# Scaling the next tile's scores before the result of the present tile in the draining steps of the last pass

## The diff under test

In steps that are `early`, VectorE does the score multiplication of the next step's tile right before `result`, where before it came at the top of the next step. The step that follows an early one leaves it out. The operations, their number and their operands are the same.

```diff
         @block.vector
         def _(dve):
+            def scaled(n, jn):
+                dve.wait_ge(score_step, SCORE // J * (n - jn % J + J))
+                dve.wait_ge(gelu_done, n + 1)
+                dve.tensor_tensor(sh[:, jn, 0:FE].rearrange("p (e f) -> p e f", e=NE), sh[:, jn, 0:FE].rearrange("p (e f) -> p e f", e=NE),
+                                  sh[:, jn, FE:FG].unsqueeze(2).broadcast_to([PT, NE, HE]), ALU.mult).then_inc(sh_done, 1)
+
             def result(s, j):
                 m, jm = s - U, j % J
                 if ok(m):
...
-                if ok(n):
-                    dve.wait_ge(score_step, SCORE // J * (n - jn % J + J))
-                    dve.wait_ge(gelu_done, n + 1)
-                    dve.tensor_tensor(sh[:, jn, 0:FE].rearrange("p (e f) -> p e f", e=NE), sh[:, jn, 0:FE].rearrange("p (e f) -> p e f", e=NE),
-                                      sh[:, jn, FE:FG].unsqueeze(2).broadcast_to([PT, NE, HE]), ALU.mult).then_inc(sh_done, 1)
+                if ok(n) and not early(s - 1):
+                    scaled(n, jn)
                 if ok(n) and jn % J == 0:
                     dve.wait_ge(weighed, n + 2)
 
...
                     dve.tensor_tensor(st[rows, r, cols], b_ts[rows, cols], st[rows, r, cols].bitcast(F32), ALU.subtract).then_inc(ts_lo, 1)
                 if early(s):
+                    n, jn = s + 1 - (U - 1), (j + 2) % U
+                    if ok(n):
+                        scaled(n, jn)
                     result(s, j)
```

## The computation

```python
xt = layernorm(x)
gate = softmax(xt @ Wg)                      # T x 8
topv, topi = top_k(gate, 2)
topv = topv / (sum(topv) + 1e-6)
scores = zeros(T, 8) with topv at topi
for e in range(8):
    h = gelu(xt @ W1[e] + b1[e])             # T x 32
    out = out + (h @ W2[e] + b2[e]) * scores[:, e:e+1]
x = x + out
```

## Baseline

| | before |
|---|---|
| time, median of 3 runs | 2646.0 us |
| profiled execution, time | 2643.0 us |
| profiled execution, span | 2641.4 us |
| TensorE matmul busy in the span | 2495.3 us (94%) |
| VectorE busy in the span | 1607.7 us (61%) |
| transposes of `sh` in steps 80 to 86 begin at | 2606.27, 2612.59, 2616.01, 2620.92, 2625.64, 2629.00, 2632.35 us |
| `result` in steps 80 to 87 begins at | 2611.40, 2614.76, 2619.66, 2624.45, 2627.82, 2631.17, 2634.55, 2636.18 us |

### Its profile

The page is one execution under the profiler, slowest core; times in us unless marked ns, Lnnn a source line. Parts: engine busy times, 40 slices in busy tenths (PEclk is TensorE's granted clock), DMA queues, the critical chain, the costliest instruction groups (busy, mean ns, idle before and its releaser), DMA issues. The chain is left out here.

```text
span 2641.4 us, 46916 instructions
## 1 busy us (share of the span) xinstructions
PE 2495.3 (94%) x13266; PEld 2102.6 (80%) x13266; DVE 1607.7 (61%) x3868; ACT 1131.9 (43%) x2237; POOL 1246.2 (47%) x1681
## 2 busy tenths in 40 slices
PE   5999999999999999988799999799996899999997
PEld 4888888888888888876588878588875788888886
DVE  4555455455545545536555557455664688888886
ACT  2323322322322332324344435344433777777773
POOL 2535434544534454436422237222275767666662
PEclk9999999999999999998899999899997999999999
DMA  6433444433344433347577776677784345444441
GB/s 168 104 95 93 124 124 106 105 100 93 100 127 119 108 102 96 93 126 148 111 244 240 237 223 115 197 236 238 240 200 87 115 144 149 146 140 149 151 137 55
DMA packets 180623, 375.38 MB, mean 142 GB/s; under 512 B 84519, under 2 KB 85287, under 8 KB 177599
## 3 DMA queue, kind: packets, MB, share of 16 engines
q1 hardware_dynamic: 108544, 322.79, 40.3%
q0 software_dynamic: 72000, 51.68, 11.8%
HBM read 174.24 MB, written 220.21 MB: 149 GB/s over the span
## 5 line engine op out<-in xcount | busy, mean ns | idle before, releaser
L574 DVE SCALAR_TENSOR_TENSOR a_ztl<-a_ring,a_zb,a_zth 128x500 fp32r<-128x500 f32 x160 | 116.4, 738 | 349.2 <-ACT a_zth L487 349.2
L89 PE MATMUL n_pp<-w_self_h,n_hth 128*125 128x512 f32 x640 | 266.4, 416 | 0.5 <-DVE n_htl L958 0.5
L91 PE MATMUL a_ring<-a_xth,a_w_lo 128*128 128x500 f32 x640 | 254.6, 398 | 0.0
L90 PE MATMUL n_pp<-w_self_l,n_hth 128*125 128x512 f32 x640 | 254.0, 397 | 0.0
L89 PE MATMUL a_ring<-a_xth,a_w_hi 128*128 128x500 f32 x640 | 249.8, 390 | 4.2 <-issue 4.2
L91 PE MATMUL n_pp<-w_self_h,n_htl 128*125 128x512 f32 x640 | 253.3, 396 | 0.0
L509 ACT ACTIVATE a_gz<-a_ring 125x256 f32<-125x256 f32 x320 | 122.1, 382 | 304.4 <-PE a_ring L91 304.0
L90 PE MATMUL a_ring<-a_xtl,a_w_hi 128*128 128x500 f32 x640 | 249.6, 390 | 0.0
L963 DVE TENSOR_TENSOR shared<-n_pp,bias 125x512 f32<-125x512 f32 x160 | 110.7, 692 | 214.4 <-PE n_pp L91 214.4
L974 ACT ACTIVATE shared<-shared,n_rnorm 125x512 f32<-125x512 f32 x160 | 115.8, 724 | 257.6 <-POOL n_rnorm L939 257.6
L937 POOL TENSOR_SCALAR n_floor<-n_ss 125x1 f32<-125x1 f32 x160 | 37.9, 237 | 389.6 <-DVE shared L950 389.6
(11 more groups left out here) (239 smaller groups left out, 7621.3 us busy)
## 6 DMA issues: line engine op xcount, KB each, us to landing
shared<-kept_p SPq DMA_DIRECT2D x120, 448.0 KB
kept_h<-shared SPq DMA_DIRECT2D x80, 448.0 KB
kept_p<-shared SPq DMA_DIRECT2D x80, 448.0 KB
kept_xb<-in_x SPq DMA_DIRECT2D x20, 1000.0 KB, 6.4
kept_xb<-bp POOLq DMA_DIRECT2D x20, 1000.0 KB, 22.9
a_x<-in_x SPq DMA_DIRECT2D x20, 896.0 KB
kept_h<-a_xn SPq DMA_DIRECT2D x40, 448.0 KB
kept_p<-a_pout SPq DMA_DIRECT2D x40, 448.0 KB
```

The costliest lines, as they stand in the source:

```text
L89: pe.matmul(out, a_hi, b_hi, start=first, stop=False)
L90: pe.matmul(out, a_hi, b_lo, start=False, stop=False)
L91: return pe.matmul(out, a_lo, b_hi, start=False, stop=last)
L574: dve.scalar_tensor_tensor(zt[1][:, m, :], ring[m][:, 0:GT], zb[:, i, m:m + 1], zt[0][:, m, :].bitcast(F32), ALU.add, ALU.subtract).then_i ...
```

## A guess before measuring

TensorE bounds the whole kernel, but a TensorE-VectorE loop sets the draining steps. Terms 0.7, 0.7, 1.35 and twice 1.05 sum to 4.85 us; forecast 2640.7 us from 2646.0, range 2637.5 to 2643.5.

## Measured

| | before | after |
|---|---|---|
| time, median of 12 runs each, in turn on the same chip | 2645.47 us | 2639.84 us |
| lowest and highest of them | 2641.52 to 2649.81 us | 2637.35 to 2645.49 us |
| profiled execution, time and span | 2643.0 and 2641.4 us | 2640.49 and 2638.9 us |
| transposes of step 80 to start of the last `result` | 29.91 us | 25.60 us |
| last `result` to the end of the span | 5.22 us | 5.23 us |

A forecast was written before the change was run, and what follows sets the result against it.

The forecast's parts named there:

- The loop and who is in it: Draining steps: transposes, ScalarE's copy, low parts and scaling bound at about 2.3 us, above TensorE's matmuls and transposes at about 1.9.
- Steps 85 and 86: Transposes of these draining steps: each gains 1.05 us, as the result and its wait for the matmuls leave the loop.
- Steps 81 and 83: Transposes of these steps: each come earlier by one result, 0.7 us; step 82 is held by hidden matmuls and gating chain.
- Step 84: Transposes of step 84: gain another 1.35 us, since they then follow the matmuls of step 83 directly.
- The clock in step 83: TensorE's pause before step 83 shrinks from 2.78 to about 2 us; if the clock stays up, about 1 us more.
- What follows the last result stays: End of the kernel: what follows the last transposes, up to the last store, stays as it is.
- The way to lose: Later results delay matmuls reusing their bank and the last stores, and the clock drops in a second stretch: about 2652 us.
- The sum and the time: Gains total 4.85 us at the last transposes; time goes from 2646.0 to 2640.7 us, chance 0.53 for faster.

## Review

### Why the prediction was right, and where its terms were off

The main cause of the gain is that VectorE's result, and its wait for the output matmuls, left the loop that paces the draining steps. Before, VectorE wrote tile m's result, which waits for TensorE's seven matmuls, and only then multiplied the next tile's hidden values by their scores, which TensorE's next transposes wait for, so each engine waited for the other. A step took 3.35 us, and with the scaling first it took 2.35. With the new order from step 83 on alone, three such gaps shrank and the stretch from the transposes of step 80 to the last result went from 28.56 to 25.54 us, 3.0 of the 4.14 us that the change gives at full clock (measured with nine unused matmuls added ahead of step 83, with which the clock stayed full). With the new order in steps 80 to 82 alone it went to 27.42 us, the other 1.1. In some executions TensorE's granted clock falls to half in step 83; in two such profiles, one before and one after, the change took the stretch from 29.91 to 25.60 us, 4.3.

Step by step:

- *The loop and who is in it.* The prediction put the new loop (transposes, ScalarE's copy, the low parts that VectorE subtracts from it, scaling) at 2.3 us and said that it, and not TensorE's matmuls at 1.9, would bound. Right: 2.35 us were measured, and taking the scaling out of that loop as well brought the last gap between transposes to 2.07 us, with TensorE not idle ahead of them. TensorE's own work is thus about 0.2 us above the 1.9 forecast; the kernel before showed that already, with 1.22 us idle in a step of 3.35, which leaves 2.13.
- *Steps 85 and 86, 1.05 us each.* Measured 1.02 and 1.00.
- *Steps 81 and 83, 0.7 us each.* Step 81 gave 0.65. By step 83 the sum was 1.11 and not 1.4: this term was too large by 0.3. The gating chain of step 82 starts on VectorE, and with the hidden values there sooner it was VectorE's own result of step 81 that held it; the chain began 0.36 us earlier, and not 0.7 as the sum carried on.
- *Step 84, 1.35 us.* Measured 1.17. It was forecast that its transposes follow the matmuls of step 83 directly. They do, but the term was too large by 0.2: before, the gap was 4.72 us with TensorE idle for 1.22 of it, so the slow transposes and matmuls of that step took 3.50, and no more than the idle time could be won. After, the gap was 3.55 us.
- *The clock in step 83.* A TensorE pause of about 2 us ahead of its transposes was forecast, down from 2.78, and 1 us more if the clock stayed up. The pause was 2.26 us and the clock fell all the same. What it costs was sized well enough: the kernel before, profiled twice, had 29.91 us with the half clock and 28.56 without, 1.35 apart. The changed kernel was 1.2 us shorter at full clock (25.60 against 24.42 with the nine matmuls).
- *What follows the last result stays.* 5.22 us before, 5.23 after; the stores, which come closer together, took nothing back. The way to lose, through matmuls that wait for the results' bank or a second drop of the clock, didn't come about: ahead of the transposes of steps 85 and 86 TensorE waited for the scaling alone, 0.21 and 0.22 us, and the granted clock was 1.00 from the end of step 83 to the last result.
- *The sum and the time.* 4.85 us were forecast for the stretch and 4.31 came. The forecast of 2640.7 us is 5.3 us below 2646.0, 0.45 more than that sum, and the prediction doesn't say where the 0.45 comes from. The median fell by 5.6 us, from 2645.47 to 2639.84. That the time moved more than the stretch is not explained by anything in the draining steps; 4.3 us lies inside the interval of 4.0 to 7.7 us. A different share of executions at half clock in the two kernels would have to favour the changed one, and the profiles point the other way, if anywhere: half clock in both of the changed kernel's, in one of two of the other. So that the median came within 0.9 us of the forecast, while the stretch fell 0.5 us short of its sum, is luck in part. Faster by over 0.2% was given just over even odds, and 0.22% was measured, with an interval that holds 0.2%.

### What to carry to other kernels

When a pipeline drains, look at what stands between an engine's wait and the next instruction that somebody else needs. An operation that feeds another engine belongs ahead of one that only waits for that engine, and the worth of the swap per step is read off as the period before less the longer of the remaining loop and the other engine's own work, here 3.35 less 2.35. For a change worth a few microseconds out of 2640, measure in the trace from a fixed instruction just ahead of the change to the last one it can move: the spans of single profiles carry the scatter of everything before. Compare such distances at the same granted clock only: here the clock alone moved one by 1.35 us.

### What the runs showed of the hardware

- **The same program has two clocks in the same step.** In the kernel before, behind a TensorE pause of 2.78 us, the transposes of step 83 took 0.86 us in one profile; behind one of 2.80 us they took 0.51 in the other. The windows view of the first (stretch, length, busy of PE, PEld, DVE, ACT, POOL, granted clock, DMA) shows the fall to half, which is 1.2 of 2.4 GHz, and the return to full. The fall came while TensorE was still idle: the clock is at 0.73 in the stretch in which TensorE is busy for 0.08 us.

```profile
2619.00:2620.00 1.00, 0.00 (x0) 0.00 (x0) 0.94 (x3) 0.00 (x0) 0.00 (x0) 1.00 0.03 4
2620.00:2621.00 1.00, 0.08 (x1) 0.11 (x2) 0.90 (x4) 0.00 (x0) 0.00 (x0) 0.73 0.00 0
2621.00:2622.00 1.00, 1.00 (x5) 0.90 (x5) 0.00 (x0) 0.19 (x1) 0.00 (x0) 0.50 0.00 0
...
2624.00:2625.00 1.00, 0.41 (x2) 0.00 (x0) 0.55 (x1) 0.00 (x0) 0.00 (x0) 1.00 0.00 0
```

  The kernel with the scaling ahead of the low parts paused for 2.12 us, ran its transposes at full clock and fell to half about 1.4 us after they had begun, in the middle of the matmuls of step 83 (granted clock 1.00 from 2622 to 2623 us, 0.63 in the next one and 0.50 from 2624 to 2626). Such a stretch cost 1.35 us in the kernel before and 1.2 us in the changed one. The Trainium skill ("TensorE: Matmul & The Clock Gate", "What's actually happening") says that the window in which activity is watched runs freely and doesn't start with the kernel, so the place where the clock changes differs from run to run. That fits two profiles of one program in which the clock of this step differs; no run here moved that window, so it is not shown to be the cause.
- **The part of the kernel that was not changed scatters by as much as the change is worth.** The transposes of step 80 started between 2606.13 and 2610.78 us in the eight profiles. The profiled spans before and after differ by 2.5 us (2641.4 and 2638.9), and the stretch from the transposes of step 80 to the last result by 4.3 us.
- **Two VectorE operations with nothing to wait for overlap in one order and not in another.** Before, the scaling started 0.67 us after the result, which took 0.75, so they overlapped a little. After, the result starts 0.45 us behind the scaling, which takes 0.42, so they don't, and the pair is 0.11 us longer (1.20 against 1.09 us). The scaling can be overlapped: in the kernel with the scaling ahead of the low parts, these started 0.34 us behind it. Which operations stand in front of the pair differs too, and no run separates that from the order.
